# Text-conditioned transformer megakernel: keys and values computed in the FFN stages, the routed FFN in the front block's program, rounding on VectorE, Wf multiplied into the gated FFN's weights

### What is the reference?

```python
x = x + L0_xcond(ctx, layernorm(x), ...)     # windowed attention, tanh
x = x + L0_ffn(layernorm(x), ...)            # 8 experts, a batch takes 2 by its mean token
for L in (1, 2, 3):
    # attention, 16 heads of 8 features, scores scaled by tau, shifted by delta
    kh = ctx @ Wk.T + bk; vh = ctx @ Wv.T + bv; qh = layernorm(x) @ Wq.T + bq
    x = x + softmax(scale * (qh kh * tau + delta)) vh @ Wo.T + bo
    x = x + ffn_L(layernorm(x))
# ffn_1: per block of 32 features a scale, values rounded to a 6-bit grid, then a linear layer
# ffn_2: gating over 8 experts, each token takes the best 2:
h = silu((X @ W1[e] + b1[e]) * (X @ W3[e] + b3[e]))
expert_outputs = h @ W2[e] + b2[e]
mixed = sum(topk_w * topk_out)               # not normalised
out = mixed @ Wf + bf
# ffn_3: each token takes the best 1 of 4 experts (relu)
```

### What was edited?

Keys, values and the product tau * bq of attention L are made in the FFN in front of it: for layer 1 in the routed FFN, for layer 2 in the quantized linear, for layer 3 in the gated FFN, each in 7 pieces, which ScalarE copies out. The attentions lose this work. The routed FFN's program stands in the front's block, and its normalisation follows the front's additions to `x` group by group. All passes of the 6-bit rounding run on VectorE. In the gated FFN, W2 and b2 of each expert are multiplied by Wf ahead of the slots, bf is added to `x` at once, b2 enters when VectorE empties the bank, `y` has 4 buffers in place of 2, and the mixing writes into `x`. The diff, cut to its core:

```diff
+class Keys:
+
+
+    PLACE = {1: 0, 2: 1, 3: 0}
+    K_PARTS = ((0, 6), (6, 12), (12, NB))
+    CHUNKS = 7
+
+    def __init__(self, nc, ctx, name, r, banks):
+        self.nc, self.r, self.banks = nc, r, banks
+        self.psum = signal(ctx, nc.semaphore(name + "_keys_psum"))
+        self.taken = signal(ctx, nc.semaphore(name + "_keys_taken"))
+
+    def bias(self, L, row):
+        return self.r.bias3[:, ROW[f"L{L}_xcond_{row}"], :]
+
+    def tensor_tau(self, L, out):
+        return self.nc.tensor.matmul(out, self.bias(L, "bq"), self.r.ones3[:, 0:NB], start=True, stop=True, skip_group_check=True)
+
+    def tensor(self, pe, L, c, done):
+
+        m, r = self.nc.tensor, self.r
+        bank = self.banks[done % len(self.banks)]
+        after(pe, self.taken, done - len(self.banks) + 1)
+        if c < 3:
+            n0, n1 = self.K_PARTS[c]
+            o = bank[:, 0:(n1 - n0) * S]
+            m.matmul(o, r.turned[f"Wk{L}"][:, :], r.ctx_cols[:, n0:n1, :], start=True, stop=False)
+            last = m.matmul(o, self.bias(L, "bk"), spread(r.ones3[:, 0:S], 1, n1 - n0), start=False, stop=True)
+        else:
+            o, lo = bank[0:S, :], G * (c - 3)
+            m.matmul(o, r.ones3[:, 0:S], spread(self.bias(L, "bv"), 1, G), start=True, stop=False, skip_group_check=True)
+            for k in range(G):
+                last = m.matmul(o[:, D * k:D * k + D], r.ctx_cols[:, lo + k, :], r.turned[f"Wv{L}"][:, :], start=False, stop=(k == G - 1), skip_group_check=True)
+        last.then_inc(self.psum, 1)
+
+    def scalar(self, act, L, c, done):
+
+        s, r, place = self.nc.scalar, self.r, self.PLACE[L]
+        bank = self.banks[done % len(self.banks)]
+        act.wait_ge(self.psum, done + 1)
+        if c < 3:
+            n0, n1 = self.K_PARTS[c]
+            last = s.activation(r.kT[place][:, n0:n1, :], bank[:, 0:(n1 - n0) * S].rearrange("p (n s) -> p n s", s=S), ACT.Copy)
+        else:
+            lo = G * (c - 3)
+            last = s.activation(r.v_nat[place][:, lo:lo + G, :], bank[0:S, :].rearrange("s (n d) -> s n d", n=G), ACT.Copy)
+        last.then_inc(self.taken, 1)
...
+        xn_all = masks.both[:, 0:NB * D].rearrange("p (n d) -> p n d", n=NB)
+
+        def prepared(engine):
+
+            engine.wait_ge(w_loaded, 16 * 12)
+            engine.wait_ge(constants_made, 1)
+
+        def outs_taken(engine):
+
+            engine.wait_ge(tanh_ready, NG)
+
+        following = ffn(ctx, (xn_all, w1, hidden), prepared, outs_taken)
...
                 for n in range(NG):
                     add_x(n)
-                dve.wait_ge(x_done, NG)
+                    dve.wait_ge(x_done, n + 1)
+                    following.x_added(dve, n)
+                following.vector(dve)
...
+    keys, b_tau = Keys(nc, ctx, "rf", r, r.bank[4:7]), r.bank[7]
+    tau_psum, tau_made = sem("tau_psum"), sem("tau_made")
...
+        def x_added(self, dve, n):
+            if n == 0:
+                self.order.link(nc.vector.memset(mean_of[:, :], 1.0 / T))
+            else:
+                self.normalise(dve, n - 1)
+            self.moments(n)
...
+            for bank, grp in zip(b_jobs, jobs):
+                for k, (src, _) in enumerate(grp):
+                    last = m.transpose(bank[:, D * k:D * k + D], src, r.ident[:, :])
+                last.then_inc(weights_turned, 1)
+            pe.wait_ge(r.bias_loaded, 16 * BIAS_LOADS)
+            outs_taken(pe)
+            keys.tensor_tau(1, b_tau[:, 0:NB]).then_inc(tau_psum, 1)
+            pe.wait_ge(weights_taken, 1)
+            for c in range(Keys.CHUNKS):
+                keys.tensor(pe, 1, c, c)
+            pe.wait_ge(r.ffn0_loads, 16 * FFN0_LOADS)
+            for b in range(NB):
+                if b % G == 0:
+                    pe.wait_ge(xn_all_ready, b // G + 1)
+                last = m.matmul(b_small[:, b:b + 1], xn[:, b, :], mean_of[:, :], start=True, stop=True)
+            last.then_inc(means_psum, 1)
+            pe.wait_ge(means_ready, 1)
...
+            link = order.link
+
+            def moments(n):
+                after(dve, normalised, n - 1)
+                x_final(dve, n * G + G - 1)
+                norm.take_moments(order, n % 2, [r.x[:, n * G + k, :] for k in range(G)])
+
+            def add_x(n):
+                dve.wait_ge(y_psum, n + 1)
+                four = slice(n * G, n * G + G)
+                v.tensor_tensor(r.x[:, four, :], r.x[:, four, :], b_y[:, :].rearrange("p (g d) -> p g d", g=G), ALU.add).then_inc(x_done, 1)
+
+            moments(0)
+            moments(1)
+            for n in range(NG):
+                act = acts[n % 2]
+                dve.wait_ge(norm.rstd_ready, n + 1)
+                after(dve, xdT_psum, n - 1)
+                norm.apply(n % 2, [tokens[n % 2][:, k, :] for k in range(G)], [r.x[:, n * G + k, :] for k in range(G)]).then_inc(normalised, 1)
+                dve.wait_ge(normalised, n + 1)
+                link(act.take_scales(v, link))
+                link(act.divide(v))
+                link(act.round(v, link))
+                link(act.take_off(v))
+                link(act.find_middles(v))
+                act.lower(v, link).then_inc(xd_ready, 1)
+                if n + 2 < NG:
+                    moments(n + 2)
+                if n > 0:
+                    add_x(n - 1)
+            dve.wait_ge(tau_psum, 1)
+            v.tensor_tensor(r.tau_bq[:, Keys.PLACE[2], :], b_tau, r.tau[:, :], ALU.mult).then_inc(tau_made, 1)
+            add_x(NG - 1)
+            dve.wait_ge(tau_made, 1)
...
-                def keys():
-                    for k, (n0, n1) in enumerate(K_PARTS):
-                        o = r.bank[k][:, 0:(n1 - n0) * S]
-                        m_.matmul(o, Wk[:, :], r.ctx_cols[:, n0:n1, :], start=True, stop=False)
-                        ones = spread(r.ones3[:, 0:S], 1, n1 - n0)
-                        m_.matmul(o, bias("bk"), ones, start=False, stop=True).then_inc(k_psum, 1)
-                    m_.matmul(b_tau_bq, bias("bq"), r.ones3[:, 0:NB], start=True, stop=True).then_inc(k_psum, 1)
-
-                def values(i):
-
-                    if i == 3:
-                        pe.wait_ge(v_ready, 1)
-                    o = r.bank[V_BANKS[i]][0:S, :]
-                    m_.matmul(o, r.ones3[:, 0:S], spread(bias("bv"), 1, G), start=True, stop=False, skip_group_check=True)
-                    for k in range(G):
-                        last = m_.matmul(o[:, D * k:D * k + D], r.ctx_cols[:, G * i + k, :], Wv[:, :], start=False, stop=(k == G - 1), skip_group_check=True)
-                    last.then_inc(v_psum, 1)
-
-                keys()
...
+            for i in range(NG):
+                link(v.tensor_tensor(r.x[:, four(i), :], r.x[:, four(i), :], spread(b_bf, 1, G), ALU.add))
+            link(v.tensor_tensor(r.tau_bq[:, Keys.PLACE[3], :], b_tau, r.tau[:, :], ALU.mult))
             dve.wait_ge(biases_ready, 1)
             dve.wait_ge(planned, 1)
+            dve.wait_ge(folded_taken, ROUNDS)
+            chosen = {}
...
                 if slot(n):
                     dve.wait_ge(out_psum, n + 1)
-                    after(dve, stored[n % 2], 16 * J * (n // 2))
-                    v.tensor_copy(y[n % 2][:, :, :], b_y[n % 2][:, 0:J * D].rearrange("p (j d) -> p j d", j=J)).then_inc(y_ready, 1)
+                    after(dve, stored[n % Y_BUFFERS], 16 * J * (n // Y_BUFFERS))
+                    v.tensor_tensor(y[n % Y_BUFFERS][:, :, :], b_y[n % 2][:, 0:J * D].rearrange("p (j d) -> p j d", j=J), spread(b2f[:, chosen[n], :], 1, J), ALU.add).then_inc(y_ready, 1)
 
             for i in range(NG):
                 dve.wait_ge(pairs_loaded[i], 16)
-                after(dve, mixedT_psum, i - 1)
-                for k, n in enumerate(tiles(i)):
-                    last = v.tensor_scalar(mixed[i % 2][:, k, :], pairs[:, n, 0, :], gates[:, 0, n:n + 1], None, ALU.mult)
+                for n in tiles(i):
+                    last = v.scalar_tensor_tensor(r.x[:, n, :], pairs[:, n, 0, :], gates[:, 0, n:n + 1], r.x[:, n, :], ALU.mult, ALU.add)
                 link(last)
-                for k, n in enumerate(tiles(i)):
-                    last = v.scalar_tensor_tensor(mixed[i % 2][:, k, :], pairs[:, n, 1, :], gates[:, 1, n:n + 1], mixed[i % 2][:, k, :], ALU.mult, ALU.add)
-                last.then_inc(mixed_ready, 1)
-                if i > 0:
-                    dve.wait_ge(final_psum, i)
-                    v.tensor_tensor(r.x[:, four(i - 1), :], r.x[:, four(i - 1), :], b_final[(i - 1) % 2][:, :].rearrange("p (g d) -> p g d", g=G), ALU.add).then_inc(x_done, 1)
-            dve.wait_ge(final_psum, NG)
-            v.tensor_tensor(r.x[:, four(NG - 1), :], r.x[:, four(NG - 1), :], b_final[(NG - 1) % 2][:, :].rearrange("p (g d) -> p g d", g=G), ALU.add).then_inc(x_done, 1)
+                for n in tiles(i):
+                    last = v.scalar_tensor_tensor(r.x[:, n, :], pairs[:, n, 1, :], gates[:, 1, n:n + 1], r.x[:, n, :], ALU.mult, ALU.add)
```

(116 more changed lines are left out.)

599 lines of the change are left out of this document (259 added, 340 removed).

### What does the profiler show before the change?

The page is one execution under the profiler, slowest core; times in us unless marked ns, Lnnn a source line. Parts: engine busy times, 40 slices in busy tenths (PEclk is TensorE's granted clock), DMA queues, the critical chain, the costliest instruction groups (busy, mean ns, idle before and its releaser), DMA issues. The chain is left out here.

```text
span 750.2 us, 16000 instructions
## 1 busy us (share of the span) xinstructions
PE 547.3 (73%) x5295; PEld 448.4 (60%) x5296; DVE 496.7 (66%) x1306; ACT 357.7 (48%) x909; POOL 416.2 (55%) x516
## 2 busy tenths in 40 slices
PE   2774998777999724779998202999746899983596
PEld 1664998745777513457777102888634577763595
DVE  4967566669888684599886650555456988866132
ACT  2250665346788400367885000555314678850363
POOL 4804233258875575578753673466605877547144
PEclk9995899988999955889999555999969799995699
DMA  4088000099960000897000111222130000012231
GB/s 143 14 261 256 1 1 0 0 140 151 149 106 2 1 1 0 172 204 133 2 2 2 37 53 53 68 76 72 36 113 0 1 3 15 16 31 98 72 96 42
DMA packets 58023, 49.22 MB, mean 66 GB/s; under 512 B 5256, under 2 KB 52046, under 8 KB 57947
## 3 DMA queue, kind: packets, MB, share of 16 engines
q1 hardware_dynamic: 53262, 39.81, 26.3%
q0 software_dynamic: 3872, 7.40, 2.9%
q10 hardware_dynamic: 816, 1.07, 0.5%
HBM read 20.19 MB, written 28.13 MB: 64 GB/s over the span
## 5 line engine op out<-in xcount | busy, mean ns | idle before, releaser
L820 POOL TENSOR_TENSOR at_exps<-at_exps,at_rtotal 128x1232 f32<-128x1232 f32 x48 | 108.0, 2250 | 67.2 <-DVE at_rtotal L878 66.9
L898 ACT ACTIVATE at_pT<-banks 77x512 f32<-77x512 f32 x192 | 103.7, 590 | 29.7 <-PE banks L955 29.7
L955 PE MATMUL banks<-ident,at_exps 128*77 128x128 f32 x768 | 107.3, 284 | 6.7 <-ACT at_pT L898 4.2
L955 PEld LDWEIGHTS banks<-ident,at_exps 128*77 128x77 f32 x768 | 86.9, 151 | 33.2 <-issue 25.5
L864 DVE TENSOR_REDUCE at_mx<-banks 128x16 f32<-128x1232 f32 x48 | 68.7, 1432 | 27.5 <-PE banks L1028 27.2
L870 DVE TENSOR_TENSOR at_exps<-banks,at_mx 128x616 f32<-128x616 f32 x96 | 72.3, 795 | 1.6
L877 DVE TENSOR_REDUCE at_total<-at_exps 128x16 f32<-128x1232 f32 x48 | 68.5, 1426 | 2.6 <-ACT at_exps L935 2.6
L1532 POOL DMA_INDIRECT gf_y_rows<-gf_y,gf_target x46 | 45.4, 987 | 41.2 <-DVE gf_y L1649 29.9
L935 ACT ACTIVATE at_exps<-at_exps 128x616 f32<-128x616 f32 x96 | 64.3, 718 | 4.7 <-DVE at_exps L870 4.7
L962 PE MATMUL banks<-at_pT,at_v_wide 77*32 77x128 f32 x1536 | 62.5, 280 | 0.1
L1025 PE MATMUL banks<-at_k_wide,at_qT 32*128 32x308 f32 x384 | 40.9, 496 | 23.1 <-DVE at_exps L870 13.2
(11 more groups left out here) (394 smaller groups left out, 1345.8 us busy)
## 6 DMA issues: line engine op xcount, KB each, us to landing
gf_scratch<-blank SPq DMA_DIRECT2D x19, 520.0 KB, 13.7
sf_scratch<-blank SPq DMA_DIRECT2D x9, 1028.0 KB, 21.7
gf_rows<-gf_scratch SPq DMA_DIRECT2D x23, 130.0 KB, 2.2
sf_rows<-sf_scratch SPq DMA_DIRECT2D x19, 128.5 KB, 2.1
raw_L_W<-in_L_ffn_W SPq DMA_DIRECT2D x1, 2048.0 KB, 10.8
L_W<-in_L_ffn_W SPq DMA_DIRECT2D x2, 1024.0 KB, 7.0
at_exps<-gf_y_rows SPq DMA_DIRECT2D x4, 512.0 KB, 5.5
L_We<-in_L_ffn_We SPq DMA_DIRECT2D x1, 1024.0 KB, 8.0
```

Of the source, the lines that this page charges most:

```text
L820: p_.tensor_tensor(e[:, :, :], e[:, :, :], spread(rtotal[n % 2][:, :], 2, S), ALU.mult).then_inc(probs_ready, 1)
L898: s.activation(pT[:, Q4 * k:Q4 * k + Q4, :], b_pT[k % 2][0:S, :], ACT.Copy).then_inc(pT_ready, 1)
L955: last = m_.transpose(b_pT[k % 2][0:S, T * i:T * i + T], exps[n % EB][:, Q4 * k + i, :], r.ident[:, :])
```

### How long did it take before?

| | |
|---|---|
| time, median of 3 executions | 753.27 us (752.17 to 754.34) |
| profiled execution, own time | 751.88 us |
| its span | 750.2 us |
| PE busy | 547.3 us (73%) |
| VectorE (DVE) busy | 496.7 us (66%) |
| GpSimd (POOL) busy | 416.2 us (55%) |
| ScalarE (ACT) busy | 357.7 us (48%) |
| mean granted TensorE clock, of full speed | 0.864 |

### What happened to the run time?

The kernel now needs 1.4% less time.

The kernel after takes 742.09 us (median of 4, 741.70 to 744.57), the kernel before 752.72 us (median of 4) beside it; the ratio is 0.9863, with a 95% interval of 0.9842 to 0.9885. That is 10.6 us faster, where 25 us were forecast. The profiled execution took 742.01 us, its span is 740.3 us.

A forecast was written before the change was run, and what follows sets the result against it. The prediction took no engine to bound the whole kernel, each stage having its own limit, with the change acting mostly at the seams. Savings of 7.5 + 6 + 4 + 5 + 3 = 25.5 us gave 728 us, range 714 to 743.

The forecast's parts named there:

- Attentions: In the three attentions: without the keys' copies and waits, 2.5 us saved for each, 7.5 us in all.
- Front and routed FFN: Block boundary and three normalisation groups go behind the front's additions: 10 us gained, less about 4 us, so 6 us.
- The 4 us booked for layer 1's keys: In the front: TensorE makes layer 1's keys before the means, which costs about 4 us.
- Slots of the gated FFN: Each of 23 slots loses a 273 ns bias matmul, 6.3 us; 4 us counted, as not every slot ends on TensorE.
- Tail of the gated FFN: After the gated FFN's slots: transposition, copy, Wf matmuls and four additions go, 5 us saved.
- Filling the sorting hole: TensorE nearly idle some 45 us while the gated FFN sorts; layer 3's keys and W2 times Wf cost nothing there.
- Rounding on VectorE: In the quantized linear: each pass takes about half alone on VectorE, but in series; 3 us gained.
- The rival named in the prediction: Quantized linear: passes no faster without GpSimd, about 20 us longer, early keys delay routed FFN, kernel 758 us; slower: chance 0.05.

### Why was the prediction right in its direction and 14 us too low?

The prediction forecast 25.5 us less and 728 us; the kernel takes 742.1 us, 10.6 us less than the kernel before. The main cause of the missing gain is the removal of TensorE's work from the start of each attention. The key and value matmuls kept its clock up while the pipeline filled. Without them TensorE waited (8.21 us before its first instruction in attention 1, 2.3 us in each early step, where the first two had been 1.6 us), and its granted clock was 0.50 to 0.57 over the first 30 us of each attention, where it had been 0.81 to 0.83; eight score matmuls took 1.41 us in place of 0.80. The first three distances from one tile's row maximum to the next grew from 4.11, 4.53 and 4.77 us to 4.84, 4.84 and 4.83 us, and the three attentions from 254.5 to 260.7 us. With the same matmuls back as pure filler, results unread, the distances were 4.11, 4.53 and 4.77 us again and the attentions took 254.4 us, and with some more filler 253.2 us; the kernel took 737.2 and 736.2 us in place of 742.1. Made in the attentions again with their copies and waits, keys and values gave 738.9 us: by the medians the move in itself lost some 3 us, and 4.1 us in the attentions. The Trainium skill, "TensorE: Matmul & The Clock Gate", section "What's actually happening", says of this: "the default state is throttled, and activity releases the throttle". The runs with filler agree: nothing but unread matmuls separates 0.51 from 0.81 in the first 30 us of attention 1.

Point by point, as the prediction had its sum:

- Attentions, forecast 7.5 us less, measured 6.2 us more: the step that failed, and 13.7 us of the 14.9 us between the sum of 25.5 us and the 10.6 us gained. The reasoning "value matmuls of 0.87 us stand twice between the first tile and its scores, so without them the attention is shorter" took durations at the higher clock and kept the clock. With filler for the keys alone the first row maximum of attention 1 did come 1.3 us earlier (7.7 in place of 9.0 us after the first statistics), but in attentions 2 and 3 only 0.1 and 0.6 us, the clock then fell to 0.50, and the attentions were 2.6 us longer in all than with the values' filler. In the kernel after the first row maximum came 8.8 us after the first statistics in each attention, where it had been 9.0, 8.5 and 7.9 us: with all of the work gone the start was no shorter. Nor did the copies and waits that went show a gain: with the filler, at a clock of 0.81 to 0.83 in the first 30 us, the three attentions came out at 254.4 us against 254.5 before. Put back in place of the filler, they made it 256.6 us, in attentions that also began longer at the lower clock; the two were not told apart.
- Front and routed FFN, forecast 6 us less, measured 2.4 us (1.1 to 2.4 us over the five profiles with this code, which took 149.5 to 150.7 us). The normalisation was to vanish behind the additions to `x`. But VectorE runs in order, and each application waits 1.25 to 1.40 us for GpSimd's reciprocal root. The last addition's operand was complete at 50.15 us and the addition (L637) began at 53.42 us, behind the rest of one such wait, an application (L273) and the moments of a group:

```profile
49.17 0.66 DVE L637 TENSOR_TENSOR x_res<-x_res,wa_upd 128x512 f32<-128x512 f32 x1
51.08 1.11 DVE L273 TENSOR_SCALAR mask_both<-x_res,rf_norm_moments,rf_norm_rstd 128x128 f32<-128x128 f32 x4 [1.25 <-POOL rf_norm_rstd L269]
53.42 0.66 DVE L637 TENSOR_TENSOR x_res<-x_res,wa_upd 128x512 f32<-128x512 f32 x1
```

  The expert decision came 3.6 us earlier, and 2.4 us of that were left at the attention. The 4 us booked for layer 1's keys were not paid where the prediction put them: those matmuls end before the last group is normalised. With no keys there the stretch was 0.9 us shorter than in the kernel after (one profile), but the expert decision came no earlier.
- Slots of the gated FFN, forecast 4 us less, measured 0.4 us. The bias matmul of 273 ns went from all 23 slots and the slot still took 3.04 us on average (3.06 before). The 273 ns were the wrong price: consecutive matmuls overlap in the trace, and in 17 of the 23 slots before the next matmul began 0.10 to 0.14 us after the bias matmul, as here:

```profile
492.43 0.27 PE L1782 MATMUL banks<-bias,ones 128*128 x1
492.53 1.06 PE L1786 MATMUL banks<-L_W,gf_hidden 128*128 x8
```

  In five of the others TensorE then waited for ScalarE's hidden layer, and the bias matmul stood inside that wait. So at most some 2.5 us were there to gain (an estimate from these distances). They were lost to waits: TensorE waits for the hidden layer in about every other slot now, and slots of 2.84 and of about 3.3 us alternate. The profile puts ScalarE's wait down to VectorE, and leaves VectorE's own without a releaser; what closes this chain was not tested.
- Tail of the gated FFN, forecast 5 us less, measured 5.9 us: right. Additions, transposition and Wf went, and `x` is ready 18.7 us after the last `y` in place of 24.6 us.
- Filling the sorting hole with the product of W2 and Wf and with layer 3's keys: free, as forecast. The first `y` comes 0.5 us earlier than before.
- Rounding on VectorE, forecast 3 us less, measured 6.4 us in its stage and 7.3 us when it alone was put back (749.4 us). The prediction halved every pass. That held for GpSimd's five passes, which took 1.06 to 1.28 us and take 0.69 us on VectorE. Of VectorE's own, one in scalar form fell from 1.20 to 0.43 us; others, such as this one of the kernel before, took 0.69 us already and still do:

```profile
L167 DVE SCALAR_TENSOR_TENSOR ql_act_near<-ql_act_step,ql_act_near 128x512 f32<-128x512 f32 x4 | 2.8, 692 | 0.1
```

  What the handovers between the engines cost was not measured apart, so how the 6.4 us divide stays open. The Trainium skill, "GPSIMD Engine Reference", section "Key points", says that GpSimd shares its SBUF interfaces with VectorE, with contention for VectorE's instructions in a 2-port mode or with two SBUF inputs; the fall from 1.20 to 0.43 us of the same VectorE pass agrees with it.

The range of 714 to 743 us held the time by 1 us only, and the centre of 728 us was far off, because one sign was wrong. The rival named in the prediction, that rounding would not get faster without GpSimd, did not happen; its 758 us do not add up from what it states, as 753.3 us less the other 22.5 us plus 20 us are 751 us.

What stays open: with keys and values back in the attentions the two later ones took 86.2 and 86.1 us, where the kernel before had 84.5 and 84.6. They began at the lower clock for 6.1 and 5.8 us (3.7 us and none before), and their first row maximum came 1.2 and 1.7 us later than before. In attention 3 that goes with the Wf matmuls that no longer run just ahead of it; putting those back alone was not tried, and for attention 2 no cause is shown.

### What carries over to other kernels?

Before work is moved away from the start of a stage that TensorE bounds later, look at whether it fills time in which TensorE would wait, and at the granted clock there: its waits are free, its clock isn't. Work taken out of a wait saves nothing and may cost the clock for the next 30 us; unread matmuls in the same place are a cheap test of that. And an operation that is hoisted into an in-order queue ahead of work that is ready takes its waits with it.

### What did the runs show of the hardware?

- Adding matmuls whose results nobody reads made the kernel faster: with 5.2 to 5.7 us more of TensorE's busy time in the first 30 us of each attention, the three attentions took 6.3 us less together (254.4 us in place of 260.7).
- Once down, the clock stayed down through a pipeline that was already working: in attention 1 TensorE was busy 17.5 of the first 30 us at the lower level, which held for 34.1 us, until 35 us after the attention's start.
- The duration of one matmul is not what it costs in a row of them: a bias matmul of 273 ns was followed by the next matmul after 0.10 to 0.14 us, and taking it out of 23 slots gained 0.4 us in all.
